# Attention over 4,096 context rows: matmuls issued in blocks of four scores and four maxima, and two PSUM banks reduced at a time

**Trace summary.** The page is one execution under the profiler, slowest core; times in us unless marked ns, Lnnn a source line. Parts: engine busy times, 40 slices in busy tenths (PEclk is TensorE's granted clock), DMA queues, the critical chain, the costliest instruction groups (busy, mean ns, idle before and its releaser), DMA issues.

```text
span 675.0 us, 15381 instructions
## 1 busy us (share of the span) xinstructions
PE 648.5 (96%) x6072; PEld 443.9 (66%) x6072; DVE 510.0 (76%) x1001; ACT 411.5 (61%) x781; POOL 49.7 (7%) x96
## 2 busy tenths in 40 slices
PE   7999998999999999997999999999999998989997
PEld 6888887655555555545767655555555465789997
DVE  5565654879999999935458799999999245867884
ACT  3423234168988888891412688888888922456662
POOL 3000000001100010000000000010000600000000
PEclk9999999969999999999899799999999999989999
DMA  6475679703414335687000134234240020115520
GB/s 225 178 259 199 227 195 293 132 17 79 96 49 95 82 63 103 143 237 138 1 0 1 30 68 95 70 75 94 49 96 1 2 93 2 30 64 187 185 95 17
DMA packets 40025, 68.58 MB, mean 102 GB/s; under 512 B 12176, under 2 KB 23064, under 8 KB 36888
## 3 DMA queue, kind: packets, MB, share of 16 engines
q1 hardware_dynamic: 39960, 67.68, 37.0%
HBM read 50.50 MB, written 17.04 MB: 100 GB/s over the span
## 4 chain that ended last, share of the span: by engine, by line
PE 89%; DVE 7%; ACT 2%; issue 1%; POOL 0%; DVEq 0%; POOLq 0%
PE psum L1288 86%; PE psum L1316 1%; DVE stats L857 1%; DVE mx L982 1%; DVE expert_lo L1211 1%; DVE x L1063 1%; PE psum L1490 0%; ACT qst L704 0%; PE psum L1351 0%; ACT pbuf L673 0%; DVE arena L1144 0%; DVE w_rows L1217 0%; DVE y L886 0%; DVE pbuf L1104 0%; ACT hT L617 0%
## 5 line engine op out<-in xcount | busy, mean ns | idle before, releaser
L982 DVE TENSOR_REDUCE mx<-psum 128x1 f32<-128x512 f32 x512 | 320.7, 684 | 22.6 <-PE psum L1288 20.5
L673 ACT ACTIVATE pbuf<-psum 128x512 f32<-128x512 f32 x512 | 274.0, 604 | 39.2 <-PE psum L1288 25.9
L1288 PEld LDWEIGHTS psum<-qst,kst 50*128 50x128 f32 x1024 | 138.8, 189 | 104.8 <-ACT pbuf L673 89.1
L1288 PE MATMUL psum<-kst,qst 50*128 50x256 f32 x1024 | 206.6, 315 | 0.2 <-ACT qst L704 0.2
L1288 PE MATMUL psum<-qst,kst 50*128 50x256 f32 x1024 | 197.0, 313 | 1.1 <-ACT pbuf L673 0.7
L1288 PE MATMUL psum<-pbuf,vst 128*17 128x256 f32 x2048 | 162.1, 390 | 0.0
L1288 PEld LDWEIGHTS psum<-kst,qst 50*128 50x128 f32 x1024 | 144.3, 189 | 1.2 <-ACT qst L704 0.4
L1288 PEld LDWEIGHTS psum<-pbuf,vst 128*17 128x17 f32 x2048 | 34.5, 95 | 35.4 <-issue 1.3
L1288 PE MATMUL psum<-to_stack 64*128 64x256 f32 (+2 forms) x227 | 51.0, 360 | 0.8 <-ACT qst L704 0.2
L1288 PEld LDWEIGHTS psum<-to_stack 64*128 64x128 f32 (+1 forms) x227 | 35.2, 197 | 10.7 <-DVE mx L982 3.9
L652 ACT ACTIVATE arena<-psum,zero_col 128x512 fp32r<-128x512 f32 x16 | 11.0, 690 | 43.4 <-PE psum L1288 43.4
(11 more groups left out here) (215 smaller groups left out, 844.8 us busy)
## 6 DMA issues: line engine op xcount, KB each, us to landing
k_parts<-arena SPq DMA_DIRECT2D x16, 1024.0 KB, 4.9
kst<-k_parts SPq DMA_DIRECT2D x64, 256.0 KB, 4.6
kst<-k_parts SPq DMA_DIRECT2D x64, 128.0 KB, 4.7
pbuf<-in_ctx SPq DMA_DIRECT2D x8, 512.0 KB, 4.4
expert_raw<-in_L_ffn_gate_w SPq DMA_DIRECT2D x4, 512.0 KB, 4.3
expert_raw<-in_L_ffn_up_w SPq DMA_DIRECT2D x4, 512.0 KB, 5.2
expert_raw<-in_L_ffn_down_w SPq DMA_DIRECT2D x4, 512.0 KB, 6.0
pbuf<-in_L_ffn_gate_w SPq DMA_DIRECT2D x4, 512.0 KB, 4.0
```

The lines of the kernel that those rows point to most:

```text
L673: nc.scalar.activation(pbuf[:, g % NBUF, n % 2 * BANK:(n % 2 + 1) * BANK], score_bank(g0, n), ACT.Exp, scale=SCALE).then_inc(probs, 1)
L982: nc.vector.tensor_reduce(mx[:, u % 2, k:k + 1], max_bank(g0, k), AX.X, ALU.max).then_inc(max_part, 1)
L1288: return nc.tensor.matmul(o, lhsT, rhs, start=start, stop=stop, **k)
```

**Starting point.**

| what | value |
|---|---|
| time, median of 3 runs | 676.85 us (673.5 to 677.77) |
| profiled execution, its own time | 676.7 us |
| profiled execution, its span | 675.0 us |
| TensorE (PE) busy | 648.5 us, 96% |
| VectorE (DVE) busy | 510.0 us, 76% |
| ScalarE (ACT) busy | 411.5 us, 61% |
| chain that ended last | PE 89%, DVE 7%, ACT 2%, issue 1% |
| stretch 200 to 300 us: PE, DVE, ACT busy, granted clock | 99.83, 89.62, 88.56 us, 1.00 |
| stretch 410 to 510 us: PE, DVE, ACT busy, granted clock | 99.99, 97.28, 87.58 us, 1.00 |

**Task.**

```python
def xattn(x, ctx, Wq, bq, Wk, bk, Wv, bv, Wo, bo):     # the first layer has no bq, bk, bv
    q = heads(layernorm(x) @ Wq + bq)      # 16 x 256 x 16
    k = heads(ctx_n @ Wk + bk)             # 16 x 4096 x 16
    v = heads(ctx_n @ Wv + bv)             # 16 x 4096 x 16
    w = softmax(q @ k.T / 4)               # 16 x 256 x 4096
    return merge(w @ v) @ Wo + bo
```

**Modification.** TensorE's order becomes four blocks per head, each of four scores interleaved with four maxima, followed by two mixes. Scores start one tile ahead of their head's first block instead of three (`LEAD`). One bank instead of two accumulates the mixes; the bank that is won joins the maxima, whose ring grows from three banks to four. The shift, the column sums and their transposes take places in the score ring of three, and are copied out by ScalarE. Of each four maxima the first two stand in neighbouring banks (5 and 6) and are reduced by one VectorE instruction over 1,024 columns; the other two have one instruction each, so a head takes 12 reductions instead of 16. The loops are as unrolled as before; what TensorE multiplies and what ScalarE exponentiates stays the same. One copy by ScalarE is added for three of the four groups of heads in each layer (`copy_turned`).

```diff
--- before.py
+++ after.py
@@ -44,8 +44,12 @@
 NBUF = 4
 MAXW = BANK
 NMAX = TT * (S // MAXW)
+LUMPS = SCORES // 4
+MAX_OPS = NMAX // 4 * 3
 AHEAD = 10
+LEAD = 1
 RING = 3
+MAX_RING = 4
 ASIDE = 3
 QUAD = 32
 EPS = 1e-5
@@ -91,17 +95,44 @@
         def bank(b, width=512):
             return psum[:, b, 0:width]
 
-        def score_bank(g0, n):
-
-            return bank((SCORES * g0 + n) % RING)
-
-        def head_bank(g0):
-
-            return 6 + g0 % 2
-
-        def max_bank(g0, k):
-
-            return bank(RING + (NMAX * g0 + k) % RING)
+        SHIFT_AT, TOTALS_AT, TURNED_AT = SCORES, SCORES + 1, SCORES + 2
+
+        def ring_order():
+
+            order = [(0, SHIFT_AT)]
+            for head in range(H):
+                for n in range(SCORES):
+                    order.append((head, n))
+                    if n == LEAD + 11 and head < H - 1:
+                        order.append((head + 1, SHIFT_AT))
+                    if n == LEAD + 7 and head and head % HQ == 0:
+                        order.append((head // HQ - 1, TOTALS_AT))
+                    if n == LEAD - 1 and head > HQ and head % HQ == 1:
+                        order.append((head // HQ - 1, TURNED_AT))
+            return {what: place for place, what in enumerate(order)}
+
+        PLACES = ring_order()
+
+        def place(layer, n, what):
+
+            return len(PLACES) * layer + PLACES[n, what]
+
+        def ring_bank(p):
+            return bank((p + 2) % RING)
+
+        mix_bank = 7
+
+        def max_bank(k):
+
+            return bank((5, 6, 4, 3)[k % MAX_RING])
+
+        def wide_max_bank():
+            return psum[:, 5:7, :].rearrange("p b n -> p (b n)")
+
+        def max_ops(k):
+
+            return 3 * (k // MAX_RING) + max(k % MAX_RING, 1)
+
 
         def pair(b):
             return psum[:, b, :].rearrange("p (t n) -> p t n", t=2)
...
-            def head(layer, it, u):
-                first = isinstance(it, int) and it == 0 and u == 0
-                g0 = H * layer + 4 * it + u
+            def head(layer, head):
+                g0 = H * layer + head
                 for n in range(SCORES):
                     act.wait_ge(scored, SCORES * g0 + n + 1)
                     g = n // 2
-                    if n % 2 == 0 and not (isinstance(g0, int) and GROUPS * g0 + g < NBUF):
+                    if n % 2 == 0 and GROUPS * g0 + g >= NBUF:
 
                         act.wait_ge(mixed, GROUPS * g0 + g - NBUF + 1)
-                    nc.scalar.activation(pbuf[:, g % NBUF, n % 2 * BANK:(n % 2 + 1) * BANK], score_bank(g0, n),
-                                         ACT.Exp, scale=SCALE).then_inc(probs, 1)
-                    if n == 4 and not first:
+                    nc.scalar.activation(pbuf[:, g % NBUF, n % 2 * BANK:(n % 2 + 1) * BANK],
+                                         ring_bank(place(layer, head, n)), ACT.Exp, scale=SCALE).then_inc(ring_read, 1)
+                    if n == LEAD - 1 and head > HQ and head % HQ == 1:
+                        copy_turned(layer, head // HQ - 1)
+                    if n == LEAD + 3 and head:
                         finish(g0 - 1)
-                    if n == 7 and u == 0 and not first:
-                        copy_totals(g0 // HQ - 1)
-                    if n == 11 and not (isinstance(it, int) and NBUF * it + u == H - 1):
-                        stack_shift(g0 + 1, 4 * it + u + 1)
-
-            def stack_shift(g0, head):
-                act.wait_ge(shift_ps, g0 + 1)
-                nc.scalar.copy(qst[SHIFT:LOW, head, :], psum[SHIFT:LOW, head_bank(g0), T:2 * T]).then_inc(shift_sb[0], 1)
+                    if n == LEAD + 7 and head and head % HQ == 0:
+                        copy_totals(layer, head // HQ - 1)
+                    if n == LEAD + 11 and head < H - 1:
+                        stack_shift(layer, head + 1)
...
@@ -974,18 +1017,31 @@
             centre_value_weights()
             dve.wait_ge(v_sb, CT * CHUNKS)
             dve.wait_ge(vo_sb, 1)
-            nc.vector.memset(psum[:, 6:8, :], 0.0).then_inc(quads_zeroed, 1)
+            nc.vector.memset(psum[:, mix_bank, :], 0.0).then_inc(quads_zeroed, 1)
 
             def head_max(g0, u, k):
 
+                slot = max_ops(k) - 1
                 dve.wait_ge(max_ps, NMAX * g0 + k + 1)
-                nc.vector.tensor_reduce(mx[:, u % 2, k:k + 1], max_bank(g0, k), AX.X,
-                                        ALU.max).then_inc(max_part, 1)
+                nc.vector.tensor_reduce(mx[:, u % 2, slot:slot + 1], max_bank(k), AX.X, ALU.max).then_inc(max_part, 1)
+
+            def wide_head_max(g0, u, k):
+
+                slot = max_ops(k) - 1
+                dve.wait_ge(max_ps, NMAX * g0 + k + 2)
+                nc.vector.tensor_reduce(mx[:, u % 2, slot:slot + 1], wide_max_bank(), AX.X, ALU.max).then_inc(max_part, 1)
+
+            def head_maxima(g0, u, ks):
+                for k in ks:
+                    if k % MAX_RING == 0:
+                        wide_head_max(g0, u, k)
+                    elif k % MAX_RING >= 2:
+                        head_max(g0, u, k)
 
             def row_max(g0, u):
 
                 b = u % 2
-                dve.wait_ge(max_part, NMAX * (g0 + 1))
+                dve.wait_ge(max_part, MAX_OPS * (g0 + 1))
                 nc.vector.tensor_reduce(mrow[:, b, :], mx[:, b, :].rearrange("p (t c) -> p t c", t=TT), AX.X,
                                         ALU.max).then_inc(max_all, 1)
 
...
-            def head(layer, it, u):
-                head = NBUF * it + u
+            def mixed_values(b):
+
+                return (o_turn[:] if b < H // HQ - 1 else bank(mix_bank, T)).rearrange("p (t j c) -> p t j c", t=TT, c=QUAD)
+
+            def head(layer, head):
                 g0 = H * layer + head
-                left = H - 1 - head if isinstance(it, int) else H
-
-                first = isinstance(it, int) and head == 0
+                left = H - 1 - head
+                settle = head > HQ and head % HQ == 1
                 if left >= 1:
-                    for k in range(AHEAD, NMAX):
-                        head_max(g0 + 1, u + 1, k)
-                    row_max(g0 + 1, u + 1)
+                    head_maxima(g0 + 1, head + 1, range(AHEAD, NMAX))
+                    row_max(g0 + 1, head + 1)
                 if left >= 2:
-                    head_max(g0 + 2, u, 0)
+                    wide_head_max(g0 + 2, head, 0)
                 if left >= 1:
-                    max_first_part(g0 + 1, u + 1)
+                    max_first_part(g0 + 1, head + 1)
                 if left >= 2:
-                    head_max(g0 + 2, u, 1)
+                    head_max(g0 + 2, head, 2)
                 if left >= 1:
-                    max_second_part(g0 + 1, u + 1)
+                    max_second_part(g0 + 1, head + 1)
                 if left >= 2:
-                    for k in range(2, AHEAD - 1):
-                        head_max(g0 + 2, u, k)
-                if u == 0 and not first:
-                    invert_sums(g0 // HQ - 1)
+                    head_maxima(g0 + 2, head, range(3, 7))
+                if settle:
+                    invert_sums(layer, head // HQ - 1)
                 if left >= 2:
-                    head_max(g0 + 2, u, AHEAD - 1)
-                if u == 0 and not first:
-                    normalise(g0 // HQ - 1)
+                    head_maxima(g0 + 2, head, range(7, 8))
+                if settle:
+                    normalise(layer, head // HQ - 1)
+                if left >= 2:
+                    head_maxima(g0 + 2, head, range(8, AHEAD))
 
             def add_bias(b, done=None):
 
...
@@ -1413,47 +1467,48 @@
                 if 0 in halves:
                     if k == 0:
                         pe.wait_ge(k_in[head % NBUF], 64 * (g0 // NBUF + 1))
-                    if NMAX * g0 + k >= RING:
-
-                        pe.wait_ge(max_part, NMAX * g0 + k - RING + 1)
+                    if NMAX * g0 + k >= MAX_RING:
+
+                        pe.wait_ge(max_part, max_ops(NMAX * g0 + k - MAX_RING))
                 r, c = SIDE * (c % 2), c // 2
                 for i in halves:
                     if aside:
                         busy_side(layer, SIDE - r)
-                    last = mm(max_bank(g0, k)[:, i * T:(i + 1) * T], qst[r:r + STACK, head, t * P:(t + 1) * P],
+                    last = mm(max_bank(k)[:, i * T:(i + 1) * T], qst[r:r + STACK, head, t * P:(t + 1) * P],
                               kst[r:r + STACK, head % NBUF, c * BANK + i * T:c * BANK + (i + 1) * T])
                 if 1 in halves:
                     last.then_inc(max_ps, 1)
                 for _ in range(aside - 2):
                     busy_side(layer, SIDE - r)
 
+            def ring_free(p):
+
+                if p >= RING:
+                    pe.wait_ge(ring_read, p - RING + 1)
+
             def shift(layer, head):
 
                 g0 = H * layer + head
+                p = place(layer, head, SHIFT_AT)
```

(192 more changed lines are left out.)

1 line of the change is left out of this document (added).

**After the run.** The edit cost 2.2% of the run time.

The changed kernel takes 692.13 us (median of 4 runs, 686.56 to 693.94) against 676.81 us before: a ratio of 1.022, 95% interval 1.016 to 1.028. The forecast was 663 us. The profiled execution took 691.41 us, its span is 689.7.

A forecast was written before the change was run, and what follows sets the result against it. VectorE was taken to set the pace at 9.75 to 9.85 us a head instead of 10.2: some 30 heads gain 12 to 13 us, the openings about 1, so 676.85 - 13.5, near 663 us, range 653 to 675.

The forecast's parts named there:

- TensorE at most 9.4 us: TensorE per attention head: a double block of 2.26 us instead of 2.44, so a head needs at most about 9.4 us.
- ScalarE less than VectorE: ScalarE per head: exponentials of 0.54 us each, 8.6 us a head, under VectorE even with two or three short copies.
- VectorE 9.75 to 9.85: VectorE per head: four wide reductions save 0.28 us, giving 9.87, perhaps 0.2 less; it sets the pace instead of 10.2.
- unlikely worst case: Waits in TensorE's queue: 0.3 us lost per block of four, 23 us of loss, 700 us; chance of slower 0.11.
- a slack of 0.1 to 0.2 us per block: Slack per block, about 0.1 to 0.2 us, said to make part of the waiting loss possible, all of it unlikely.
- the 9.8 us forecast: Time of an attention head, with VectorE setting the pace at 9.75 to 9.85 us instead of 10.2.
- the 120 blocks that the prediction counts: Blocks of four over which a loss of 0.3 us each would come to 36 us against a gain of 13.
- the 2.26 forecast: TensorE's double block: 0.22 + 6 x 0.12 + 0.20 + 2 x 0.56 = 2.26 us instead of 2.44, or less.
- 1.23 was forecast: VectorE's reduction of 1,024 columns: at 1.07 ns per element about 1.23 us, 1.17 as a pitch against 1.24 for two.
- the 1 us forecast: Openings of the layers, where maxima run alone: a gain of about 1 us.
- the likely case: Whole kernel: about 663 us, 653 to 675, with a chance of 0.72 of being faster by over 1%.

**Why the prediction was wrong.**

**The main cause.** The prediction said 663 us, faster; the kernel took 692.13 against 676.81, slower by 2.2%. Issued in blocks of four, the fourth score tile of a block has no free bank of its own in a ring of three. TensorE must wait until ScalarE has exponentiated the block's first tile, and the two mixes and the next block stand behind that wait in its queue. The loop is the first score tile, with the maximum tile issued beside it, 0.54 us, its exponential 0.60, hand-over 0.05, the fourth such pair of tiles 0.44, two mixes 0.98: 2.61 us, where two of the old blocks took 2.44. Three blocks of 2.61 and one of 2.95, which has the shift in it, make a head of 10.77 us instead of 10.2. With the block order taken back (and ScalarE's copy of the finished mixes two exponentials earlier), and every other part of the change kept, the kernel took 668.54 us where the kernel before took 672.11 on the same chip, a ratio of 0.996. On another chip, where the kernel before took 671.59, the changed kernel with half of the first exponential of each block left out took 668.22 us; with half of the third left out, as much work less, 690.15 us. So it is the latency of one exponential in the loop, and not the load of an engine.

**The step that failed.** The prediction added up what each engine needs per head and let the largest sum set the pace: TensorE at most 9.4 us, ScalarE less than VectorE, VectorE 9.75 to 9.85. Its sum put the wait for a score bank at nothing, and here that wait set the pace. It named the right wait (the fourth score on the first's exponential) but gave it as an unlikely worst case, set against a slack of 0.1 to 0.2 us per block that was never put round the loop. Measured against the 9.8 us forecast, a head of 10.77 is 0.24 us more per block of four; over the 120 blocks that the prediction counts this makes 29 us, about what lies between 663 and 692. The trace of the kernel before was enough to see it: a first pair 0.22 + 0.28 us, an exponential 0.60, a fourth pair 0.22 + 0.20, two mixes at 2 x 0.56, together 2.64 us a block against 2.44 (2.54 if the fourth pair takes 0.12 in place of 0.22). The measured block is 2.61.

**What was right, and why it was worth nothing.** TensorE did need less. Two mixes in a row take 0.98 us against 2 x 0.56, and without the wait a block would be 2.12 us by estimate (0.22 + 6 x 0.12 + 0.20 + 0.98), less than the 2.26 forecast; the saving turned into idle time before the fourth pair. The wide reduction lasted 1.217 us where 1.23 was forecast, and saves 0.07 us for two tiles. With narrow reductions in its place the kernel took 687.46 us, ratio 1.024, which can't be told from the change's 1.022. VectorE had stopped being a bound: it rests 39.0 us before its reductions, before the change 22.6. Whether the openings, where the maxima run alone, gained the 1 us forecast isn't shown: the stretch from the first row maximum to the second was 1.3 and 1.8 us shorter in the two layers, but it moves with the granted clock (9.91 us at 1.00 and 12.70 at 0.50 in the two layers of one kernel, the one with the block order taken back). The price of the worst case, 700 us, was nearer to the truth than the likely case.

**What the trace alone shows.** In the last head and a half of each layer VectorE has no maxima left, and the mixes still come 2.60 us apart; before, ScalarE ran its exponentials there at 0.54 us each without a rest. This tail costs 3.0 us in each layer, and in it the loop turns without VectorE.

**The gap as a sign.** The Trainium skill, "Perfetto Trace Analysis", section "Optimization Strategy", says that the same gap repeating on the engine that should be saturated can mean that SBUF or PSUM is too small for the next tile. The trace agrees: TensorE's idle time of 0.19 to 0.27 us stands before the fourth pair of block after block, and it is the three score banks that are short. The section "Optimizing Scalar/DVE Operations" of the same page says that larger operations can improve throughput if the engine is saturated; the condition is what matters here, since VectorE was not saturated any more (91.82 us busy in a stretch of 100, before the change 97.28), and merging two tiles changed nothing: 1.022 with it, 1.024 without.

**What stays open.** Blocks of four on the old banks took 719.72 us, ratio 1.068, far slower than the change itself, and a head took 11.46 us. With the new banks but the maxima on three of them it was 706.13 us, ratio 1.047 with an interval of 1.031 to 1.063, and 11.14 us a head; with four of them 687.46, 1.024 and 10.77 (all three with narrow reductions, each ratio to the kernel before on its own chip). So the fourth maximum bank buys back about half of the difference; a block of four maxima on three banks has the same shape of loop through VectorE, but that this is how it costs the time is argued and wasn't isolated. Which of the other moves (the shift, the sums, the accumulator) buys back the rest wasn't tried. Another path of about the same length runs beside the loop: the fourth exponential of a block waits for a mix to give back its buffer of weights, and in blocks in which ScalarE has a copy to do as well, the chain of waits goes that way. In a block without a copy ScalarE rests 0.18 us before the first exponential, so there that path isn't the one that holds. More buffers of weights weren't tried, nor was a fourth score bank, the most direct test of the loop.

**What to carry to other kernels.**

Before work is issued in larger blocks, compare the block with the ring it writes to. With a block longer than the ring, its last tile waits for the consumer's first, and the period can be the length of the loop instead of the busiest engine's sum: produce one tile, consume it, produce the one that waited, and all that stands behind it in that queue. Put that loop in numbers from the timeline (here 2.64 us against 2.44) before counting what the larger block saves, and read an engine's busy share as free capacity only if no such loop is longer.

**What the runs showed of the hardware.**

Two mixes in a row, sixteen matmuls on four column groups, take 0.98 us from the first to the next instruction, where one takes 0.56: the second costs 0.42. That leaves an estimated 0.14 us of a lone mix for the turn between it and the scores and maxima around it, which no run isolated. Handing over from TensorE to ScalarE or back took only 0.02 to 0.05 us in this loop (the "issue" pieces of the chain; the ends of matmuls are modelled in it); what makes the loop long is the work itself.
